# The first block's values read from SBUF, and the transfers of a transformer layer dealt anew to two queues

**Profiler page.** One profiled execution on the slowest core, in us unless ns is written; L12 is line 12 of the kernel. 1 busy time (PEld: TensorE's weight loads), 2 busy tenths in 40 slices (PEclk: granted clock), 3 DMA queues, 4 the chain that ended last, 5 costly groups with the idle time before them and its releaser, 6 DMA issues.

```text
span 2011.4 us, 39025 instructions; the slowest of 8 cores (1962.0 to 2011.4 us)
## 1 busy us (share of the span) xinstructions
PE 1682.0 (84%) x15872; PEld 810.3 (40%) x15872; DVE 827.5 (41%) x1585; ACT 1326.5 (66%) x1402; POOL 227.1 (11%) x334
## 2 busy tenths in 40 slices
PE   1334575988899889888999999999999999998697
PEld 1222333444344334344444444444444444443343
DVE  3537764274437332633227332363321622213532
ACT  1445664435664677567876898779999899897020
POOL 2212100030003000200003000120000200001100
PEclk9856787999999999999999999999999999999798
DMA  9999985357745754465436654285533643322322
GB/s 185 192 228 275 249 184 121 90 133 139 127 93 146 149 121 98 111 147 126 137 72 169 145 131 115 62 193 143 133 84 75 175 120 115 83 73 54 111 78 42
DMA packets 145729, 262.83 MB, mean 131 GB/s; under 512 B 16656, under 2 KB 82192, under 8 KB 145552
## 3 DMA queue, kind: packets, MB, share of 16 engines
q1 hardware_dynamic: 120672, 171.05, 34.3%
q0 software_dynamic: 24880, 89.27, 20.3%
HBM read 202.46 MB, written 57.80 MB: 129 GB/s over the span
## 4 chain that ended last, share of the span: by engine, by line
PE 58%; DMA 14%; ACT 12%; issue 8%; DVE 7%; POOL 1%; SPq 0%; ACTq 0%; DVEq 0%; POOLq 0%
PE ps_f L637 17%; PE ps_f L625 13%; PE ps_av L586 13%; PE ps_s L565 13%; ACT PT L672 4%; DMA w1c<-scr_w 4%; DMA w1raw<-w_in 4%; ACT g L685 4%; DMA scr_v<-xn 2%; DMA w2raw<-w_in 2%; DVE stat L723 2%; ACT L685 1%; ACT L672 1%; DVE hst L834 1%; DMA out<-xr 1%
## 5 line engine op out<-in xcount | busy, mean ns | idle before, releaser
L672 ACT ACTIVATE PT<-ps_s 128x1024 bf16<-128x1024 f32 (+3 forms) x1152 | 1034.2, 951 | 406.3 <-PE ps_s L565 384.3
L625 PE MATMUL ps_f<-xn2f,w1c 128*128 128x512 bf16 x2048 | 500.5, 387 | 38.4 <-DMA w1c<-scr_w 32.2
L637 PE MATMUL ps_f<-w2r,g 128*128 128x512 bf16 x2048 | 490.2, 380 | 0.1
L586 PE MATMUL ps_av<-vt,PT 128*128 128x65 bf16 x8448 | 386.8, 197 | 98.3 <-DVE y_win L754 50.6
L586 PEld LDWEIGHTS ps_av<-vt,PT 128*128 128x128 bf16 x8448 | 304.6, 99 | 281.5 <-issue 237.6
L834 DVE TENSOR_SCALAR hst<-ps_f,stat 128x512 f32<-128x512 f32 x256 | 207.1, 810 | 479.0 <-PE ps_f L625 408.3
L565 PE MATMUL ps_s<-kq,kt 64*128 64x512 bf16 x1792 | 312.5, 391 | 42.7 <-ACT PT L672 38.5
L625 PEld LDWEIGHTS ps_f<-xn2f,w1c 128*128 128x128 bf16 x2048 | 185.1, 99 | 238.1 <-issue 53.1
L637 PEld LDWEIGHTS ps_f<-w2r,g 128*128 128x128 bf16 x2048 | 182.8, 98 | 177.6 <-issue 2.9
L565 PEld LDWEIGHTS ps_s<-kq,kt 64*128 64x128 bf16 x1792 | 75.8, 93 | 279.5 <-issue 141.6
L843 DVE TENSOR_TENSOR o<-ps_f,b2b 128x512 f32<-128x512 f32 x64 | 44.2, 691 | 292.6 <-PE ps_f L637 292.5
(11 more groups left out here) (54 smaller groups left out, 879.2 us busy)
## 6 DMA issues: line engine op xcount, KB each, us to landing
w1c<-scr_w SPq DMA_DIRECT2D x256, 256.0 KB, 3.0
vt<-scr_v SPq DMA_DIRECT2D x288, 130.0 KB, 2.6
xr<-x_in POOLq DMA_DIRECT2D x60, 512.0 KB, 9.0
kt<-scr_k SPq DMA_DIRECT2D x224, 128.0 KB, 3.2
w1raw<-w_in SPq DMA_DIRECT2D x32, 512.0 KB, 12.7
w2raw<-w_in SPq DMA_DIRECT2D x32, 512.0 KB, 10.8
out<-xr POOLq DMA_DIRECT2D x32, 512.0 KB, 4.0
out<-o POOLq DMA_DIRECT2D x32, 512.0 KB, 6.3
```

The lines of the kernel that those rows point to most:

```text
L586: mm = pe.matmul(ps_av[:, h, 66 * qb:66 * qb + 65], PT[s % 3][:, h, P * qb:P * (qb + 1)], vt[n % NB][:, kc % 4, 65 * h:65 * h + 65], start ...
L625: mm = pe.matmul(ps_f[b], w1c[chunk % 4][:, c, :], xn2f[w % 2][:, c, :], start=(c == 0), stop=(c == 7))
L637: mm = pe.matmul(ps_f[b], g[:, k, P * t:P * (t + 1)], w2r[:, k, 512 * dh:512 * (dh + 1)], start=(k == 0), stop=(k == 31))
L672: exp = act.activation(PT[s % 3][:, :, c0:512], ps_s[s % 2][:, :, c0:512], AF.Exp, bias=-SHIFT, scale=0.125).then_inc(s_exp, 1)
```

**Starting point.**

- executions: 2010.69 and 2164.22 us, median 2087.45
- profiled execution: 2012.92 us
- span of its slowest core (core 4): 2011.4 us
- spans of the eight cores: 1962.0 to 2011.4 us
- TensorE busy: 1682.0 us (84%)
- ScalarE busy: 1326.5 us (66%)
- VectorE busy: 827.5 us (41%)
- DMA, hardware queue: 171.05 MB, 34.3% of 16 engines
- DMA, GpSimd's queue: 89.27 MB, 20.3% of 16 engines
- HBM: 202.46 MB read, 57.80 MB written
- chain that ended last: PE 58%, DMA 14%, ACT 12%, issue 8%, DVE 7%

**Task.**

```
n1  = layernorm(x)                       # x: 4096 x 1024 f32 on each core
q = k = v = n1 split into 16 heads of 64
w   = causal softmax(q k^T / 8);  y = w v
x1  = x + layernorm(y)
h   = gelu(layernorm(x1) @ bw1 + b1)     # bw = mean|w| of a row * sign(w)
out = x1 + layernorm(h @ bw2 + b2)       # hidden size 4096
```

**Patch.** A tile `v0` in SBUF (8,320 bytes of each partition, over space that W2's raw pieces 0 and 1 use later, and 128 bytes of its signs) takes the normed rows of window 0, and the P·V products and transposes of window 0 read it there. It is stored in one transfer for the later windows. The first six tiles don't wait for a store before they are normed. The raw weights go through GpSimd's queue; x, keys, values and the residual's stores go through SyncE's. The raw pieces from 28 on wait until window 0's P·V products are done. `LOAD` becomes 3.2 (2.6) and `AHEAD` 9.0 (0.6).

```diff
-LOAD_AT, LOAD, AHEAD, GATE = 12.0, 2.6, 0.6, 2.2
+LOAD_AT, LOAD, AHEAD, GATE = 12.0, 3.2, 9.0, 2.2
...
-                if i >= 2 and (stage_of[tiles[i - 2]] < 4 or xn_free[i % 2] > pe) or dve > pe + 0.5:
+                if i >= 6 and (stage_of[tiles[i - 2]] < 4 or xn_free[i % 2] > pe) or dve > pe + 0.5:
...
-            if (turned >= i - (1 if i < 32 else 3) and LOAD_AT + LOAD * (i + 1) <= pe and act <= pe + GATE
+            if (turned >= i - (1 if i < 32 else 3) and (i < 28 or av_at >= first[1]) and LOAD_AT + LOAD * (i + 1) <= pe and act <= pe + GATE
...
+    v0 = at("v0", [P, NP, 4, VW], BF16, 8192)
...
+                    if w == 0:
+                        values = v0[:, p, kc, :]
+                    else:
+                        n = VN[(w, p, kc // 4)]
+                        values = vt[n % NB][:, kc % 4, :]
+                        if kc % 4 == 0:
+                            pe.wait_ge(s_v[n % NB], 16 * (n // NB + 1))
...
+            for hc in range(4):
+                load_w1raw(hc)
...
-                elif name == "ln1a":
-                    tc = ev[1]
-                    i = TILE[("ln1", tc)]
-                    pool.wait_ge(s_xn, tc + 1)
-                    pool.dma_start(out=scr_v[:, :, tc, :].rearrange("a p c -> p a c"),
-                                   in_=xn[i % 2]).then_inc(s_vst[i % 2], 16)
-                    load_x(i + NX)
...
-                    pool.wait_ge(s_x1, n + 1)
-                    pool.dma_start(out=out_t[n], in_=xr[TILE[("st", n)] % NX]).then_inc(s_x1st[t], 16)
...
+                elif name == "w1a":
+                    hc = ev[1]
+                    if 1 <= hc < 29:
+                        pool.wait_ge(s_w1s, hc)
+                        pool.wait_ge(s_w1r, (hc + 1) // 2)
+                        load_w1raw(hc + 3)
+                    if hc >= 28:
+                        if hc == 28:
+                            pool.wait_ge(s_av, PAIR_END[(0, NP - 1)] + 1)
+                            pool.wait_ge(s_vwin0, 16)
+                        load_w2raw(hc - 28)
...
+                    sp.wait_ge(s_xn, tc + 1)
+                    if tc == 3:
+                        sp.wait_ge(s_cst, 8)
+                        sp.dma_start(out=scr_v[:, :, 0:4, :].rearrange("a p t c -> p a (t c)"),
+                                     in_=v0.rearrange("p a t c -> p a (t c)")).then_inc(s_vwin0, 16)
+                    elif tc >= 4:
+                        sp.dma_start(out=scr_v[:, :, tc, :].rearrange("a p c -> p a c"),
+                                     in_=xn[i % 2]).then_inc(s_vst[i % 2], 16)
+                    load_x(i + NX)
...
+                elif name == "x1":
+                    n = 4 * ev[1] + ev[2]
+                    sp.wait_ge(s_x1, n + 1)
+                    sp.dma_start(out=out_t[n], in_=xr[TILE[("st", n)] % NX]).then_inc(s_x1st[n % 4], 16)
+                elif name == "t2" and ev[2]:
+                    stored_x(4 * ev[1] + ev[2] - 1)
```

More of the change, by code:

```diff
@@ L450, in build_program @@
     for i, (kind, n) in enumerate(tiles):
-        if kind == "ln1":
+        if kind == "ln1" and n >= 4:
             stored[i % 2] += 16
@@ L478, in build_program @@
     vlist, klist = [], []
-    for w in range(NW):
+    for w in range(1, NW):
         for p in range(NP):
@@ L487, in build_program @@
     for s, (w, p, kc, c0) in enumerate(steps):
-        VLAST[VN[(w, p, kc // 4)]] = s
+        if w:
+            VLAST[VN[(w, p, kc // 4)]] = s
         if kc < 4 * w:
@@ L512, in build_program @@
     s_xr = [sem(f"s_xr{i}") for i in range(NX)]
-    s_x0 = [sem(f"s_x0{i}") for i in range(NX)]
+    s_vwin0 = sem("s_vwin0")
     s_ve1 = sem("s_ve1")
@@ L546, in pe_program @@
         def pe_program(pe):
-            pe.wait_ge(s_cst, 7)
+            pe.wait_ge(s_cst, 8)
             for ev in order:
@@ L575, in pe_program @@
                     pair = NP * w + p
-                    n = VN[(w, p, kc // 4)]
-                    if kc % 4 == 0:
-                        pe.wait_ge(s_v[n % NB], 16 * (n // NB + 1))
+                    if w == 0:
[5 more added lines that the diff above has]
+                            pe.wait_ge(s_v[n % NB], 16 * (n // NB + 1))
                     if kc == 0 and pair >= 1:
@@ L587, in pe_program @@
                                            PT[s % 3][:, h, P * qb:P * (qb + 1)],
-                                           vt[n % NB][:, kc % 4, 65 * h:65 * h + 65],
+                                           values[:, 65 * h:65 * h + 65],
                                            start=(kc == 0 and qb == 0), stop=(kc == 4 * w + qb),
@@ L598, in pe_program @@
                     pe.wait_ge(s_xn, tc + 1)
+                    rows = v0[:, :, tc, :] if tc < 4 else xn[TILE[("ln1", tc)] % 2]
                     for a in range(NP):
-                        tr = pe.transpose(ps_fb[b][:, P * a:P * (a + 1)],
-                                          xn[TILE[("ln1", tc)] % 2][:, a, 1:P + 1], ident)
+                        tr = pe.transpose(ps_fb[b][:, P * a:P * (a + 1)], rows[:, a, 1:P + 1], ident)
                         if a == 0 and u:
@@ L727, in x_is_loaded @@
             def x_is_loaded(i):
[L728 to L731, removed]
+                dve.wait_ge(s_xr[i % NX], 16 * (i // NX + 1))
             def xn_is_free(i):
-                if i >= 2:
+                if i >= 6:
                     kind, n = tiles[i - 2]
@@ L766, in dve_program @@
                     xn_is_free(i)
-                    dve.tensor_scalar(out=xn[i % 2][:, :, 1:P + 1],
+                    rows = v0[:, :, tc, :] if tc < 4 else xn[i % 2]
+                    dve.tensor_scalar(out=rows[:, :, 1:P + 1],
                                       in0=xr[i % NX].rearrange("p (a c) -> p a c", c=P),
@@ L906, in pool_program, with load_w1raw, load_w2raw @@
             pool.memset(mhalf, -0.5).then_inc(s_cst, 1)
[L907 to L911, removed]
+            pool.memset(v0[:, :, :, 0:VW:VW - 1], 1.0).then_inc(s_cst, 1)
+            pool.wait_ge(s_cst, 8)
+            def load_w1raw(hc):
+                pool.dma_start(out=w1raw[hc % 4], in_=w1_in[hc]).then_inc(s_w1d[hc % 4], 16)
+            def load_w2raw(n):
+                pool.dma_start(out=w2raw[n % 4], in_=w2_in[n // 4][:, D * (n % 4):D * (n % 4 + 1)]
+                               ).then_inc(s_w2d[n % 4], 16)
+            for hc in range(4):
+                load_w1raw(hc)
             for ev in order:
@@ L965, in pool_program @@
                     pool.dma_start(out=scr_w1[hc], in_=stg1[hc % 8]).then_inc(s_w1st[hc % 8], 16)
+                elif name == "w1a":
[9 more added lines that the diff above has]
+                        load_w2raw(hc - 28)
+                elif name == "w2a":
+                    n = 4 * ev[1] + ev[2]
+                    if 1 <= n < 29:
+                        pool.wait_ge(s_w2s, n)
+                        pool.wait_ge(s_w2r, (n + 1) // 2)
+                        load_w2raw(n + 3)
             for t in range(4):
@@ L981, in load_v @@
                     w, p, c = vlist[n]
+                    if p == 0 and c == 0:
+                        sp.wait_ge(s_vwin0, 16)
                     if p == 0 and c == w:
@@ L998, in load_w1c, with load_x, stored_x @@
                     sp.dma_start(out=w1c[n % 4], in_=scr_w1[n % 32]).then_inc(s_w1c[n % 4], 16)
[L1000 to L1007, removed]
+            def load_x(i):
+                if i < len(tiles):
+                    sp.dma_start(out=xr[i % NX], in_=x_in[tiles[i][1]]).then_inc(s_xr[i % NX], 16)
+            def stored_x(n):
+                i = TILE[("st", n)] + NX
+                if i < len(tiles):
+                    sp.wait_ge(s_xn2, n + 1)
+                    sp.wait_ge(s_x1st[n % 4], 16 * (n // 4 + 1))
+                    load_x(i)
             for i in range(NX):
-                sp.dma_start(out=xr[i], in_=x_in[tiles[i][1]]).then_inc(s_x0[i], 16)
-            for hc in range(4):
-                load_w1raw(hc)
+                load_x(i)
             sp.dma_start(out=b1_sb, in_=b1_in).then_inc(s_b1, 16)
@@ L1032, in sp_program @@
                     w, p, kc, c0 = steps[s]
-                    if kc % 4 == 3:
+                    if w and kc % 4 == 3:
                         n = VN[(w, p, kc // 4)]
@@ L1038, in sp_program @@
                 elif name == "ln1a":
-                    rows[0] = ev[1] + 1
-                    load_v(len(vlist))
+                    tc = ev[1]
+                    i = TILE[("ln1", tc)]
+                    sp.wait_ge(s_xn, tc + 1)
[7 more added lines that the diff above has]
+                    load_x(i + NX)
+                    rows[0] = tc + 1
+                    load_v(len(vlist))
+                elif name == "t1":
+                    tc, w = ev[1], ev[1] // 4
+                    if tc % 4 == 3 and w + 1 < NW:
+                        drained(sp, *[("t1", 4 * w + t) for t in range(4)])
+                        sp.dma_start(out=scr_k[:, :, 512 * w:512 * (w + 1)].rearrange("a p q -> p a q"),
```

(11 more changed lines are left out.)

**Forecast.** The prediction took the end as set by a start preparing weights, with DMA nearly full, and a body with TensorE nearly always busy. Its sum was 2011 - 30 (earlier attention) - 8 (weights' end, DMA work) + 5 (waits, stores) = 1978 us, range 1940 to 2018.

**Outcome.** Run time went down by 1.2%.

| | before | after |
|---|---|---|
| executions | 10 | 11 |
| median of all, lowest to highest | 2027.34 us, 2000.33 to 2164.22 | 1995.74 us, 1989.23 to 2084.06 |
| ratio, 95% interval | | 0.9883, 0.9839 to 0.9926 |
| profiled execution | 2012.92 us | 2011.23 us |
| span of its slowest core | 2011.4 us (core 4) | 2009.7 us (core 6) |

The change made the kernel 1.2% faster, about 24 us of 2011.

What follows compares the result with a forecast made beforehand.

Steps and rivals of the forecast that it cites:

- The chain of the first block: Start, window 0: without two stores and a load before the first P·V product, its 32 steps start roughly 40 us earlier.
- Earlier attention worth 25 to 35 us by the looser bound: First 350 us: the plan's looser bound lets 30 to 40 more steps run, each about 0.8 us of ScalarE: 25 to 35 us.
- The weights' end, 5 to 10 us earlier: Near 330 us: raw weights still load on full DMA engines, so their end moves little, perhaps 5 to 10 us.
- The in-order engines against it: Start: ScalarE still waits for raw weights between exponentials; with the residual's stores, 5 us against the change.
- The queues, minus 5 us: Residual's stores, now issued between prefetches, together with blocking on in-order engines, cost 5 us.
- the strongest way to the other side: Body: SyncE's residual waits delay later loads, costing TensorE 1.5 us for each of 32 tiles: about 2025 us; slower, 0.08.

**Why the prediction was right in its direction and wrong in its terms.**

**What made the kernel faster.** The main cause is that window 0's values stay in SBUF and are stored once, in long rows. With that part alone the kernel took 1976.46 us, 0.9821 of the kernel before (0.9787 to 0.9856); with all of the change but that part it took 1.0032 of it (0.9991 to 1.0073). Nothing else in the change shows a gain, and the new constants seem to cost.

**The forecast and its sum.** The prediction took 30 us off for attention done earlier, 8 for the weights' end and the shorter DMA work, put 5 back for SyncE's waits, and gave 1978 us, 0.984 of the 2011 us it started from. Measured was 0.9883 (0.9839 to 0.9926), so the expected 33 us were 24.

**The chain of the first block: right in size, but the waits were not all of it.** It read from the chain of waits that two stores and a load (18.78, 25.00 and 8.18 us) kept the first P·V product until 67 us, and forecast window 0 about 40 us earlier. Over eight cores the first P·V product moved from 66.9 to 28.0 us, and window 0's last exponential from 148.6 to 103.9 us, 44.7 us. That nothing is computed before 67 us was read wrongly: signs and transposes of raw weights run there, and window 0's first exponential starts at 47.9 us. And with the waits gone, but window 0 stored in four short-row stores, the first P·V product came at 50.9 us and the last exponential at 144.8 us, only 3.8 us earlier.

**Earlier attention worth 25 to 35 us by the looser bound: this is the step that failed.** It counted 30 to 40 more exponentials by 350 us, each worth 0.8 us (which makes 24 to 32 us), and gave that to the new constants of the plan. The count was near (26 more, 111.2 against 85.0), the worth was not. The constants alone on the old kernel got 15 more done by 350 us and took 1.0029 of the time (0.9976 to 1.0081). The plan puts 95 exponentials ahead of W2's last sign instead of 72. Had they filled idle time, ScalarE would have waited less up to that sign. It did not: averaged over eight cores, its idle time up to that sign was 147.3 us before and 156.7 us with the constants alone; beside the new values it was 121.5 us without and 125.1 us with them, and beside new values and new queues 120.6 us both times. In this last pair the waits in front of signs fell from 80.7 to 59.8 us and those in front of exponentials rose from 29.6 to 50.4: the waits only moved. So the 23 exponentials, 19 us at 818 ns each, went on top, and W2's last sign moved back by these 19 us and the change of the waits: 18.0, 20.7 and 26.4 us in the three pairs of kernels that differ only in the constants (283.4 to 301.4, 284.4 to 305.1, 310.6 to 337.0). Window 0's feed-forward, which needs W2 for its second half, ended 31 to 40 us later in the same pairs, and by 450 us the lead in exponentials had turned into a lag (135.6 to 129.1, 132.0 to 130.6, 120.5 to 117.0). An exponential done early is worth its time only where its engine would have stood still.

**What the constants cost.** With the old constants put back in the changed kernel the ratio is 0.9811 instead of 0.9883; beside the new values and the old queues it is 0.9821 instead of 0.9882; alone they give 1.0029. Three pairs have the same sign, 0.3 to 0.7%, but the intervals of each pair meet (0.9741 to 0.9880 and 0.9839 to 0.9926 in the first), and the profiled executions do not agree on it: the mean span is 24.3 and 7.0 us longer with the new constants in two pairs, and 6.5 us shorter beside the new values and old queues (1963.3 against 1969.8). No pair of ratios shows a gain; a cost is likely and not shown. Which of the two constants it would be was not tried.

**The weights' end, 5 to 10 us earlier: right number, wrong reason.** It moved 9.2 us (310.6 to 301.4), as the sum of two large opposite moves. The values alone brought it 26.2 us forward, and beside new values and queues the constants took 18.0 us back (283.4 against 301.4). The prediction held the DMA engines to be full, with a share of 0.92 to 0.98, and so took the raw weights' time as given. The share was full of slow work. Splitting window 0's store into four, 4,096 rows of 260 bytes in place of 1,024 of 1,040, took the stretch from 25 to 50 us from 257 to 147 GB/s (means of eight cores) at nearly the same share (1.06 and 0.96), and the kernel from 1976.46 to 1990.98 us. The prediction named these rows and gave them a part of 8 us; the split costs 14.5. It also issues the stores earlier, and that part of the cost was not measured apart. The Trainium skill, page "DMA: Bandwidth & Descriptors", section "Specifications", has a transfer of at least 512 bytes as the least for line rate, with a read-modify-write below it; the lower rate with rows of 260 bytes (147 against 257 GB/s) agrees, while no run here shows what the engine does inside.

**The in-order engines against it: seen, and under-weighed.** The prediction said that ScalarE still waits for raw weights between exponentials. With four short stores window 0's first exponential came at 48.2 us, as late as before (47.9), though its values were in SBUF: on the slowest core ScalarE waited 19.75 us for a raw piece that stood before it in the order. So the values pay twice, once by the wait that they remove and once by the DMA time that they free for the transfers that everyone waits for next.

**The queues, minus 5 us, and the strongest way to the other side.** The sum had 5 us against the change for waits of the in-order engines and the residual's stores; and as the strongest way to the other side SyncE's waits for residual tiles were to cost 1.5 us for each of 32 tiles, 48 us. The changed kernel with the old queues has 0.9882 against 0.9883; the values alone have 0.9821 with the old queues and 0.9811 with the new ones; the constants have 1.0029 and 1.0032. Three pairs say that the queues are worth nothing that can be measured: 48 us, 2.4%, are ruled out, while 5 us, 0.25%, are less than the intervals can tell. The body is as long as before (1413.1 against 1409.2 us in the profiled executions, 1405.2 with the old constants and the new queues).

**The range.** The median of 1995.74 us lies in 1940 to 2018 and a change within 2% was held the likeliest. That the total came so near is luck: a term of 30 us that was zero or below, and a part worth 36 us by itself that stood in the sum with 8, err in opposite ways.

**What to carry to other kernels.**

A DMA share near 1 says that the engines are occupied, not that bytes are moving; look at GB/s beside it, and where it is halved (151 against 277 here) look for short rows, since the transfers that are on the path get slower beside them. Putting work ahead in a static order is a gain only if it lands in idle time of its in-order engine: count that engine's waits up to the milestone, and if they stay the same, the milestone has simply moved back. When a change has three parts, run the parts: here the one that made the kernel faster gave at least as much alone (0.9821) as in company (0.9883).

**What the runs showed of the hardware that was not expected.**

Other transfers are slower beside the short rows. Worked out from the DMA records of the first 110 us, as means of eight cores: the 4,096-byte packets of GpSimd's queue took 318 ns with four short-row stores and 241 ns with one long-row store, those of SyncE's queue 343 and 271 ns.

The same stores look different on the two queues. After the change the page of the profile counts 45,152 packets under 512 bytes, before 16,656, with almost the same bytes: 28,496 more. On SyncE's queue each 260-byte row is a packet of its own, 4,096 of them in the first 110 us of the changed kernel at 49 ns; on GpSimd's queue the same kind of store shows as packets of 4,160 bytes, 16 rows, at 484 ns in the kernel with four stores. The Trainium skill, page "DMA: Bandwidth & Descriptors", section "SWDGE vs HWDGE vs iDMA", has a packet as preferably up to 4,096 bytes and up to 64 descriptors; the packets of GpSimd's queue agree but for 64 bytes, those of SyncE's do not fill it. Per row the packets took 49 ns on the one and 30 ns (484 / 16) on the other, and the three pairs of kernels that differ only in the queues show no time from it.
